# Reordering each engine's step in a fused normalise, project, convolve, scan and gate kernel

## The chip, the cores and the metric

The kernel runs on one core of one Trainium2 chip. The metric is device time in microseconds (us) of one execution, from the first to the last instruction of that core and what lies around them. The engines are named as in the profile: PE is TensorE (matmuls), DVE is VectorE, ACT is ScalarE, POOL is GpSimd, SP is SyncE, which here only issues transfers. SPq and ACTq rows are transfers issued by SP and ACT.

## What is computed

```
x: (8, 96, 96, 256) float32
h  = layernorm(x) * ln_g + ln_b
x_in, gate = split(h @ w_in + b_in)            # 256 -> 2 x 256 channels
gate = sigmoid(gate)
u  = silu(depthwise_conv3x3(x_in) + conv_b)
# two-way linear scans with decay a, along rows and along columns of each image
y  = 0.5 * (bid(rows of u) + bid(columns of u))
out = x + (y * gate) @ w_out + b_out
```

The sigmoid is computed as tanh of half its argument: y * sigmoid(v) is, up to a factor folded into `w_out`, y * (1 + tanh(v / 2)).

## The kernel before

An image has 9216 tokens. Tokens are cut into jobs of 384, so an image has 24 jobs. The scans work on one unit at a time: one image and one half (128) of the channels, so there are 16 units. After a prologue the program is written out as 16 **periods** n = 0 to 15, one for each unit, and each period has 12 **steps** s = 0 to 11. There is no loop at run time and no scheduler: each engine has its own instruction list, in the order in which its `step` function names things, and waits on semaphores.

In period n four stages run side by side.

- The **x job** (`gx`): a tile of x for a later image is normalised (`norm_x`, ACT, in place in `xa`), transposed on PE (`turn` into PSUM tile `ps_x`, line 589), scaled and copied to `xt_x` on ACT (line 787), projected on PE (`project`, line 595, again into `ps_x`), and copied on ACT to `xs` (line 823). The copy to `xs` raises `x_out`, and SP stores `xs` to DRAM for the convolution (line 355). Since `ps_x` holds both the transposed tile and the projection, the next x transposes wait for `x_out`.
- The **convolution** of the next unit: each step has two planes b = 0 and 1 (`conv_plane`, PE line 616, PSUM banks of `ps_c`) from the rows in `cb`, and ACT applies silu (line 742) into `slot`. In steps 7 to 11 ACT also copies the twelve row chunks of the unit, turned, to `u_col` (`copy_rows`, line 754): the dictionaries `EARLY` = {8: (1), 9: (3), 10: (6, 7), 11: (9, 10)} and `LATE` = {7: (0), 8: (2), 9: (4, 5), 10: (8), 11: (11)} say which chunk goes at which of two places of ACT's step.
- The **scans** of this unit on DVE: two pairs of forward and backward scans in each step (lines 1064 and 1083), with the additions of results between them. In the first half of the period (steps 0 to 5) the columns are scanned, in the second half the rows. Steps 6, 7 and 8 have additions with one turned operand (line 1101), which take 1.4 us each where others take 0.9.
- The **gate job** (`gg`, in periods 2 to 15) of the image scanned before: a tile of x is loaded again to one of three `xg` buffers, normalised to `xn_g` (`norm_g`, ACT line 719), transposed on PE into `ps_g` (line 589), copied to `xt_g` (ACT line 780), projected into `ps_g` (line 595), and tanh is applied (ACT line 805, in place in `ps_g`). DVE's `gate_values` (line 1131) makes `sg` = (tanh + 1) * `sg`, where `sg` came from DRAM with the scan's sums, and raises `y_done`. PE's `project_out` (lines 626 and 628) multiplies `sg` by `w_out` into `ps_o`, DVE adds the residual (`add_residual`, line 1125, one step later), and ACT stores the result (`store_out`, line 761).

DVE's step is: scan pair, `add_residual` of the last job, additions, scan pair, `gate_values`, layer norm statistics of x job gx + 2 (`stats`, lines 1041 and 1046), additions. POOL turns the statistics into the scale and shift of each token: four small operations (lines 906, 907, 911, 913), a copy to a ring (line 916, which raises `x_nums`), and a copy of an older entry of the ring for the gate job (line 926, `ln_gt`, which raises `ln_copied`). So the statistics that DVE makes in step s are used by ACT's `norm_x` in step s + 1, and the copy behind them in POOL's list by `norm_g` in the same ACT step. SP's list holds the loads of `cb`, `xa`, `xg`, `sg` and of the decay table `tab`, and the stores of `xs` and of the finished sums in `slot` (`store_sums`, line 482). The first `store_sums` of a period waits for `s_ready`, which DVE raises when the last additions of the period before are done (line 1199), and ACT's first silu of a period waits for that store (`s_stored0`), since it writes over `slot`.

## Time and profile before

| | us |
|---|---|
| median of 3 runs | 3006.23 (3004.13 to 3006.29) |
| the profiled execution | 2996.27 |
| its span, first to last instruction | 2994.5 |
| PE busy | 2764.9 (92%) |
| DVE busy | 2777.0 (93%) |
| ACT busy | 1867.2 (62%) |
| POOL busy | 1211.9 (40%) |
| granted PE clock, mean | 0.981 |

The profile lists the instructions of each engine with their start and duration, and, where an engine was idle before one, what released it. A matmul's end is modelled, so rows on PE are best read from start to start. Rows are merged where equal instructions follow each other (x6: six of them).

### The profile page before, as it was taken

Reading aid. Unit: us, or ns where it says so; the run is one execution under the profiler, and the core shown is the slowest. Engines: PE = TensorE matmul, PEld = TensorE weight load, DVE = VectorE, ACT = ScalarE, POOL = GpSimd, SP = SyncE. Lnnn points to the kernel's source line nnn. Section 1 sums busy time; section 2 is a strip of 40 time slices with the busy share of each in tenths; the row PEclk is TensorE's granted clock in tenths of the full one; section 3 lists DMA queues with packets and bytes.
Section 4 is the critical chain, followed back from the end, with each engine's and each line's share of the span. In section 5 each row is a group of like instructions: output and inputs, shape, how many; then the busy total and the mean of one; then the engine's idle time right before and its main releaser. Section 6 shows DMA issues by size and latency. Waiting matters only on the chain.

```text
span 2994.5 us, 48703 instructions
## 1 busy us (share of the span) xinstructions
PE 2764.9 (92%) x17480; PEld 1623.8 (54%) x17480; DVE 2777.0 (93%) x3280; ACT 1867.2 (62%) x3226; POOL 1211.9 (40%) x1157
## 2 busy tenths in 40 slices
PE   4887767999999999999999999999999999999869
PEld 3443323555556555555555555555655555555548
DVE  7549999999999999999999999999999999889995
ACT  5653536576666757667675766667575766758620
POOL 4325656353433535364453546355353433111100
PEclk9998897999999999999999999999999999999999
DMA  5977787989899898989989898998989899897767
GB/s 150 312 206 190 217 226 210 290 248 306 247 280 272 258 299 244 300 246 289 272 250 305 241 313 243 280 283 265 294 239 304 246 294 274 274 286 231 253 207 272
DMA packets 427952, 779.68 MB, mean 260 GB/s; under 512 B 42816, under 2 KB 282944, under 8 KB 427712
## 3 DMA queue, kind: packets, MB, share of 16 engines
q1 hardware_dynamic: 398832, 700.27, 80.8%
q10 hardware_dynamic: 28880, 76.30, 6.5%
q8 instruction: 140, 2.29, 0.3%
q14 instruction: 100, 0.82, 0.1%
HBM read 539.71 MB, written 236.72 MB: 259 GB/s over the span
## 4 chain that ended last, share of the span: by engine, by line
issue 43%; POOL 32%; PE 15%; DVE 7%; DMA 2%; ACT 1%; SPq 0%; POOLq 0%; ACTq 0%; DVEq 0%
POOL ln_x L911 10%; POOL lt L906 6%; POOL ln_x L913 6%; POOL lt L907 5%; PE ps_o L628 4%; PE ps_c L616 4%; POOL ln_gt L926 3%; PE ps_g L595 3%; PE ps_x L595 2%; POOL ln_ring L916 2%; PE ps_g L628 1%; DVE hs L1101 1%; DVE hs L1064 1%; DMA xg<-in_x_dram 1%; DVE hs L1083 1%
## 5 line engine op out<-in xcount | busy, mean ns | idle before, releaser
L616 PE MATMUL ps_c<-cb,wc 128*32 128x380 f32 (+1 forms) x9216 | 833.5, 498 | 23.3 <-ACT slot L742 16.6
L906 POOL TENSOR_SCALAR lt<-mv 128x3 f32<-128x3 f32 x192 | 212.3, 1106 | 1288.1 <-DVE mv L1046 1288.1
L595 PE MATMUL ps_x<-xt_x,w_in_sb 128*128 128x384 f32 x1616 | 575.6, 499 | 0.0
L628 PE MATMUL ps_o<-w_out_sb,sg 128*128 128x256 f32 x2016 | 538.7, 399 | 0.0
L616 PEld LDWEIGHTS ps_c<-cb,wc 128*32 128x32 f32 x9216 | 267.0, 111 | 474.5 <-issue 435.7
L595 PE MATMUL ps_g<-xt_g,w_in_sb 128*128 128x384 f32 x1344 | 478.4, 499 | 9.9 <-ACT xt_g L780 9.9
L628 PEld LDWEIGHTS ps_o<-w_out_sb,sg 128*128 128x128 f32 x2016 | 434.6, 256 | 72.0 <-issue 31.6
L595 PEld LDWEIGHTS ps_x<-xt_x,w_in_sb 128*128 128x128 f32 x1616 | 294.4, 191 | 272.7 <-issue 108.1
L719 ACT ACTIVATE xa<-xa,ln_x 128x256 f32<-128x256 f32 x606 | 320.0, 600 | 145.9 <-POOL ln_ring L916 145.8
L805 ACT ACTIVATE ps_g<-ps_g,more 128x384 f32<-128x384 f32 x336 | 172.9, 553 | 364.8 <-PE ps_g L595 364.8
L595 PEld LDWEIGHTS ps_g<-xt_g,w_in_sb 128*128 128x128 f32 x1344 | 241.5, 189 | 243.0 <-issue 95.2
L719 ACT ACTIVATE xn_g<-xg,ln_gt 128x256 f32<-128x256 f32 x504 | 266.5, 594 | 164.3 <-issue 161.6
L780 ACT ACTIVATE xt_g<-ps_g,cols 128x384 f32<-128x384 f32 x336 | 207.3, 668 | 243.8 <-PE ps_g L589 243.2
L911 POOL TENSOR_TENSOR ln_x<-lt,mhalf 128x3 f32<-128x3 f32 x192 | 350.0, 1823 | 16.4 <-ACT xa L719 0.4
L754 ACT ACTIVATE u_col<-slot 128x768 f32<-128x768 f32 x192 | 293.6, 1584 | 0.0
L1101 DVE TENSOR_TENSOR hs<-hs,u_col 128x768 f32<-128x768 f32 x192 | 280.7, 1509 | 0.0
L926 POOL COPY ln_gt<-ln_ring 128x6 f32<-128x6 f32 x168 | 128.9, 767 | 324.1 <-ACT xn_g L719 324.1
L742 ACT ACTIVATE slot<-ps_c,cols 128x384 f32<-128x384 f32 x384 | 222.1, 589 | 22.5 <-PE ps_c L616 14.9
L1131 DVE SCALAR_TENSOR_TENSOR sg<-ps_g,sg 128x768 f32<-128x768 f32 x168 | 159.8, 951 | 65.2 <-ACT ps_g L805 59.7
L787 ACT ACTIVATE xt_x<-ps_x,cols 128x384 f32<-128x384 f32 x328 | 202.3, 673 | 0.2
L1041 DVE BATCH_NORM_STATS2 bst<-xa 128x6 f32<-128x256 f32 x534 | 190.7, 415 | 6.4 <-DMA xa<-in_x_dram 6.4
L913 POOL TENSOR_TENSOR ln_x<-lt,ln_x 128x3 f32<-128x3 f32 x192 | 189.4, 986 | 15.0
(111 smaller groups left out, 3948.1 us busy)
## 6 DMA issues: line engine op xcount, KB each, us to landing
cb<-xin_scratch SPq DMA_DIRECT2D x768, 192.0 KB, 5.4
tab<-ratio_scratch SPq DMA_DIRECT2D x384, 384.0 KB, 5.6
xa<-in_x_dram SPq DMA_DIRECT2D x204, 384.0 KB, 5.0
xg<-in_x_dram SPq DMA_DIRECT2D x183, 384.0 KB, 6.4
xin_scratch<-xs SPq DMA_DIRECT2D x178, 384.0 KB, 5.8
out_dram<-xg ACTq DMA_DIRECT2D x169, 384.0 KB, 5.5
scan_scratch<-slot SPq DMA_DIRECT2D x84, 768.0 KB, 8.3
sg<-scan_scratch SPq DMA_DIRECT2D x168, 384.0 KB, 4.2
```

The lines of the kernel that those rows point to most:

```text
L595: ins = pe.matmul(ps_t[:, j, 0:JOB], w_in_sb[:, k, first + j * P:first + (j + 1) * P], src[:, k, :], start=(k == 0), stop=(k == KH - 1))
L616: ins = pe.matmul(acc[b][WIDE * g:WIDE * (g + 1), :, lo:hi], wc[:, j, g, dw + 1, b, :], cb[e][:, g, :, lo + dw:hi + dw], start=(dw == 0), ...
L628: ins = pe.matmul(o, parts[k].rearrange("c (p i) -> c i p", i=TILES)[:, t, :], w_out_sb[:, k, :], start=False, stop=(k == KH - 1))
L719: ins = act.activation(dst[:, t, :], src[:, t, :], ACT.Identity, bias=numbers[:, TILES + t:TILES + t + 1], scale=numbers[:, t:t + 1])
L742: ins = act.activation(slotc[j][:, bass.ds(s, 1), :, b, :].rearrange("p o m w -> p (o m) w"), acc[b][:, :, :], ACT.Silu, bias=cb_c[:, j:j ...
L754: act.activation(u_col[:, :, c * CR:(c + 1) * CR].rearrange("p w r -> p r w"), slot[j][:, c * CR:(c + 1) * CR, :], ACT.Copy).then_inc(ucol ...
L780: ins = act.activation(xt_g[:, k, :], ps_g[:, k, 0:JOB], ACT.Identity, bias=b_c[:, k:k + 1], scale=g_c[:, k:k + 1])
L906: pool.tensor_scalar(lt[:, 0, :], mv[:, :, 1], 1.0, LN_EPS, ALU.mult, ALU.add).then_inc(ln_step, 1)
L911: pool.tensor_tensor(ln_x[e][:, 0:TILES], lt[:, 0, :], mhalf[:, :], ALU.pow).then_inc(ln_step, 1)
L913: pool.tensor_tensor(ln_x[e][:, TILES:2 * TILES], lt[:, 1, :], ln_x[e][:, 0:TILES], ALU.mult).then_inc(ln_step, 1)
L926: pool.tensor_copy(ln_gt[:, :], ln_ring[:, g % RING, :]).then_inc(ln_copied, 1)
L1101: dve.tensor_tensor(rows, rows, turned, ALU.add).then_inc(u_col_read, 1)
```

## The change

On each of PE, ACT and SP the parts of a step come in another order, one of them moves to the next step, and the tanh has another destination.

- PE's step is now: x transposes, both convolution planes, gate transposes, output projection of the **last** step's job, x projection, gate projection. Behind the last period's steps stands one more output projection.
- ACT's step is now: tanh of the last step's gate job (`gate_tanh`), copy of the x transposes, `EARLY` copies, silu of both planes of this step, copy of the gate transposes, `norm_x`, `norm_g`, `store_out`, copy to `xs`, `LATE` copies. Before, the silu of plane 1 was done in the step after.
- tanh reads `ps_g` and writes `xt_g` in SBUF. DVE's `gate_values` reads `xt_g`. So PE's gate transposes wait for the tanh (`g_act`) and not for `y_done`, and ACT's copy of the gate transposes to `xt_g` waits for `y_done`.
- SP's step issues the loads of `xa` and `xg` and the store of `xs` ahead of `store_sums(0)` and of the load of `sg`; the load of `sg` still waits for the output projection of the job before.

```diff
@@ PE step
-                    if gate:
-                        pe.wait_ge(g_norm, finished(gg))
-                        pe.wait_ge(y_done, before(gg))
-                        turn(ps_g, xn_g, g_turned)
                     if x and has_x(n, s):
...
                     if conv:
                         conv_plane(n, 1 - par, s, e, 0)
-                    if conv and s == PER_UNIT - 1:
                         conv_plane(n, 1 - par, s, e, 1)
                     if gate:
-                        pe.wait_ge(g_evac, finished(gg))
-                        project(ps_g, xt_g, D, g_proj)
-                    if conv and s < PER_UNIT - 1:
-                        conv_plane(n, 1 - par, s, e, 1)
+                        pe.wait_ge(g_norm, finished(gg))
+                        pe.wait_ge(g_act, before(gg))
+                        turn(ps_g, xn_g, g_turned)
+                        if gg > 0:
+                            project_out(gg - 1, [sg[:, k, :] for k in range(KH)])
                     if x and has_x(n, s):
                         pe.wait_ge(x_evac, finished(gx))
                         pe.wait_ge(x_out, before(gx))
                         project(ps_x, xt_x, 0 if gx < JOBS else D, x_proj)
                     if gate:
-                        project_out(gg, [sg[:, k, :] for k in range(KH)])
+                        pe.wait_ge(g_evac, finished(gg))
+                        project(ps_g, xt_g, D, g_proj)
@@ ACT
+            def gate_tanh(g):
+
+                act.wait_ge(g_proj, finished(g))
+                for j in range(KH):
+                    ins = act.activation(xt_g[:, j, :], ps_g[:, j, 0:JOB], ACT.Tanh, bias=hbg_c[:, j:j + 1], scale=0.5)
+                ins.then_inc(g_act, 1)
@@ ACT step
+                    if gate and gg > 0:
+                        gate_tanh(gg - 1)
...
-                    if conv and s > 0:
-                        silu(n, 1 - par, s - 1, 1)
                     if conv:
                         for c in EARLY.get(s, ()):
                             copy_rows(n, 1 - par, c, scan)
-                    if conv and s == PER_UNIT - 1:
                         silu(n, 1 - par, s, 0)
                         silu(n, 1 - par, s, 1)
                     if gate:
+                        act.wait_ge(g_turned, finished(gg))
+                        act.wait_ge(y_done, before(gg))
...
                     if x and has_x(n, s, 1):
                         norm_x(gx + 1, 1 - e)
-                    if gate and not (static and n == 2 and fixed and s == 0):
-                        store_out(gg - 1, (s - 1) % 3)
                     if gate and gg + 1 < TAIL:
                         norm_g(n, s + 1)
+                    if gate and gg > 0:
+                        store_out(gg - 1, (s - 1) % 3)
@@ DVE
-                    dve.scalar_tensor_tensor(out=sg[:, :, :], in0=ps_g[:, :, 0:JOB], scalar=1.0, in1=sg[:, :, :],
+                    dve.scalar_tensor_tensor(out=sg[:, :, :], in0=xt_g[:, :, :], scalar=1.0, in1=sg[:, :, :],
```

On PE, in any step of periods 2 to 14, before (from the end of one step's output projection to the start of the next's):

```order
L628 MATMUL ps_o<-w_out_sb,sg 128x256 x2
L589 MATMUL ps_g<-ident,xn_g 128x128 x6
L589 MATMUL ps_x<-ident,xa 128x128 x6
L616 MATMUL ps_c<-cb,wc 32x384 x4
L616 MATMUL ps_c<-cb,wc 32x4x95 x8
L595 MATMUL ps_g<-xt_g,w_in_sb 128x384 x4
L616 MATMUL ps_c<-cb,wc 32x384 x4
L616 MATMUL ps_c<-cb,wc 32x4x95 x8
L595 MATMUL ps_x<-xt_x,w_in_sb 128x384 x4
L626 MATMUL ps_o<-bo,ones 128x256
```

And now:

```order
L628 MATMUL ps_o<-w_out_sb,sg 128x256 x2
L595 MATMUL ps_x<-xt_x,w_in_sb 128x384 x4
L595 MATMUL ps_g<-xt_g,w_in_sb 128x384 x4
L589 MATMUL ps_x<-ident,xa 128x128 x6
L616 MATMUL ps_c<-cb,wc 32x384 x4
L616 MATMUL ps_c<-cb,wc 32x4x95 x8
L616 MATMUL ps_c<-cb,wc 32x384 x4
L616 MATMUL ps_c<-cb,wc 32x4x95 x8
L589 MATMUL ps_g<-ident,xn_g 128x128 x6
L626 MATMUL ps_o<-bo,ones 128x256
```

The gate projection (`ps_g<-xt_g`) has moved from the middle of the step to its end, and the output projection stands behind the transposes of the next job.

On ACT, at the start of a period (step 0, behind the last `LATE` copy), with the semaphores that each row waits for, before:

```order
L780 ACTIVATE xt_g<-ps_g,cols 128x384 [waits g_proj,g_turned]
L780 ACTIVATE xt_g<-ps_g,cols 128x384
L787 ACTIVATE xt_x<-ps_x,cols 128x384 [waits x_proj,x_turned]
L787 ACTIVATE xt_x<-ps_x,cols 128x384
L805 ACTIVATE ps_g<-ps_g,more 128x384 [waits g_proj]
L805 ACTIVATE ps_g<-ps_g,more 128x384
L742 ACTIVATE slot<-ps_c,cols 128x4x96 [waits s_stored0,conv_done]
L719 ACTIVATE xa<-xa,ln_x 128x256 [waits x_nums]
```

And now:

```order
L761 ACTIVATE xt_g<-ps_g,more 128x384 [waits g_proj]
L761 ACTIVATE xt_g<-ps_g,more 128x384
L787 ACTIVATE xt_x<-ps_x,cols 128x384 [waits x_proj,x_turned]
L787 ACTIVATE xt_x<-ps_x,cols 128x384
L741 ACTIVATE slot<-ps_c,cols 128x4x96 [waits s_stored0,conv_done]
L741 ACTIVATE slot<-ps_c,cols 128x4x96 [waits conv_done]
L802 ACTIVATE xt_g<-ps_g,cols 128x384 [waits y_done,g_turned]
L802 ACTIVATE xt_g<-ps_g,cols 128x384
L718 ACTIVATE xa<-xa,ln_x 128x256 [waits x_nums]
```

The silu that waits for the store of the sums now stands ahead of the copy of the gate transposes (`xt_g<-ps_g,cols`), and the tanh (`xt_g<-ps_g,more`) is the first thing of the step.

On SP, at the start of an even period, before:

```order
L482 DMA scan_scratch<-slot 128x1536 [waits s_ready]
L520 DMA sg<-scan_scratch 128x2x384 [waits o_proj,s_stored0]
L386 DMA xa<-in_x_dram 128x768 [waits x_turned]
L355 DMA xin_scratch<-xs 512x1x192 [waits x_out]
L506 DMA tab<-ratio_scratch 128x768 [waits scan_b]
L391 DMA xg<-in_x_dram 128x768 [waits o_stored1]
```

And now:

```order
L386 DMA xa<-in_x_dram 128x768 [waits x_turned]
L355 DMA xin_scratch<-xs 512x1x192 [waits x_out]
L391 DMA xg<-in_x_dram 128x768 [waits o_stored1]
L482 DMA scan_scratch<-slot 128x1536 [waits s_ready]
L535 DMA sg<-scan_scratch 128x2x384 [waits o_proj,s_stored0]
L506 DMA tab<-ratio_scratch 128x768 [waits scan_b]
```

The tile loads and the store of `xs` no longer stand behind the wait for `s_ready`.

## Rows read from the trace of the kernel before

**Rows 1.** Timeline of PE, starts of period 2 and period 15 (start, duration, instruction, idle).
```profile
507.16 1.54 PE L589 MATMUL ps_g<-ident,xn_g 128*128 128x128 f32 x6 [11.68 <-ACT xn_g L719]
...
2759.39 0.82 PE L589 MATMUL ps_g<-ident,xn_g 128*128 128x128 f32 x6
```

**Rows 2.** Windows: period 7, busy time of PE, PEld, DVE, ACT, POOL; clock.
```profile
1377.58:1550.61 173.03, 169.72 (x1093) 100.15 (x1092) 168.24 (x196) 117.31 (x205) 80.00 (x73) 1.00 0.92 274
```

**Rows 3.** Timeline of PE, period 7, step 2 and the start of step 3.
```profile
1407.50 0.82 PE L589 MATMUL ps_g<-ident,xn_g 128*128 128x128 f32 x6
...
1410.96 2.85 PE L595 MATMUL ps_g<-xt_g,w_in_sb 128*128 128x384 f32 x8
1413.74 2.13 PE L616 MATMUL ps_c<-cb,wc 128*32 128x384 f32 x24
1415.80 2.85 PE L595 MATMUL ps_x<-xt_x,w_in_sb 128*128 128x384 f32 x8
1418.48 0.27 PE L626 MATMUL ps_o<-bo,ones 128*128 128x256 bf16 x1
...
1421.60 0.82 PE L589 MATMUL ps_g<-ident,xn_g 128*128 128x128 f32 x6
```

**Rows 4.** Timeline of ACT: tanh, x normalisation and xs copy of step 2; copies of step 9.
```profile
1413.85 0.56 ACT L805 ACTIVATE ps_g<-ps_g,more 128x384 f32<-128x384 f32 x1 [2.66 <-PE ps_g L595]
...
1415.26 1.58 ACT L719 ACTIVATE xa<-xa,ln_x 128x256 f32<-128x256 f32 x3
...
1418.69 1.05 ACT L823 ACTIVATE xs<-ps_x,cols 128x384 f32<-128x384 f32 x2 [0.22 <-PE ps_x L595]
...
1520.78 2.97 ACT L754 ACTIVATE u_col<-slot 128x768 f32<-128x768 f32 x2
```

**Rows 5.** Timeline of DVE, period 7, from gate_values of step 7 to that of step 8.
```profile
1486.98 0.93 DVE L1131 SCALAR_TENSOR_TENSOR sg<-ps_g,sg 128x768 f32<-128x768 f32 x1
...
1489.22 2.94 DVE L1101 TENSOR_TENSOR hs<-hs,u_col 128x768 f32<-128x768 f32 x2
...
1502.60 0.97 DVE L1131 SCALAR_TENSOR_TENSOR sg<-ps_g,sg 128x768 f32<-128x768 f32 x1
```

**Rows 6.** Timeline of POOL behind the statistics of that step 7, period 7.
```profile
1489.40 2.83 POOL L906 TENSOR_SCALAR lt<-mv 128x3 f32<-128x3 f32 x1 [9.10 <-DVE mv L1046]
...
1500.94 1.76 POOL L926 COPY ln_gt<-ln_ring 128x6 f32<-128x6 f32 x1
```

**Rows 7.** Timeline of POOL behind the statistics of step 7, period 5.
```profile
1141.26 1.39 POOL L906 TENSOR_SCALAR lt<-mv 128x3 f32<-128x3 f32 x1 [2.36 <-DVE mv L1046]
...
1147.64 0.19 POOL L926 COPY ln_gt<-ln_ring 128x6 f32<-128x6 f32 x1
```

**Rows 8.** Timeline of POOL behind the statistics of step 1, period 7.
```profile
1403.27 0.87 POOL L906 TENSOR_SCALAR lt<-mv 128x3 f32<-128x3 f32 x1 [8.57 <-DVE mv L1046]
...
1408.63 0.19 POOL L926 COPY ln_gt<-ln_ring 128x6 f32<-128x6 f32 x1
```

**Rows 9.** Timeline of DVE, end of period 7: gate_values of step 11 and s_ready.
```profile
1546.19 0.96 DVE L1131 SCALAR_TENSOR_TENSOR sg<-ps_g,sg 128x768 f32<-128x768 f32 x1 [1.01 <-ACT ps_g L805]
...
1552.07 0.06 DVE L1199 MEMSET state<- 128x2 f32 x1
```

**Rows 10.** Timeline of SP, starts of periods 6 and 8: sums stored, then sg loaded.
```profile
1204.05 0.34 SPq L482 DMA_DIRECT2D scan_scratch<-slot  x1
1207.32 0.38 SPq L520 DMA_DIRECT2D sg<-scan_scratch  x1
...
1552.15 0.34 SPq L482 DMA_DIRECT2D scan_scratch<-slot  x1
1557.37 0.38 SPq L520 DMA_DIRECT2D sg<-scan_scratch  x1
```

**Rows 11.** The page's transfers: KB each, median us from issue to landing.
```profile
xg<-in_x_dram SPq DMA_DIRECT2D x183, 384.0 KB, 6.4
```

**Rows 12.** Timeline of PE, period 0: two convolution planes, run soon behind an idle stretch.
```profile
225.17 5.74 PE L616 MATMUL ps_c<-cb,wc 128*32 128x384 f32 x48
```

More of the change, by code:

```diff
@@ L512, in step @@
                         load_conv_input(s, e)
+                    if x and has_x(n, s, 2):
+                        g = x_job(n, s)
+                        wait_alone(sp, x_turned, finished(g))
+                        load_x(g + 2, e)
+                    if x and has_x(n, s, -1) and not (static and n == 0 and s == 0):
+                        if s == 0:
+                            store_conv_input(sp, n - 1, 1 - par, PER_UNIT - 1)
+                        else:
+                            store_conv_input(sp, n, par, s - 1)
+                    if gate:
+                        g = g_job(n, s) + 1
+                        if not static or n > 2 or s > 1:
+                            wait_alone(sp, o_stored[(s + 1) % 3], ((n - 2) * (PER_UNIT // 3) + (s + 1) // 3) * 16)
+                        load_xg(g, (s + 1) % 3)
                     if storing and s == 0:
@@ L638, in step @@
                     gx, gg = x_job(n, s), g_job(n, s)
-                    if gate:
-                        pe.wait_ge(g_norm, finished(gg))
-                        pe.wait_ge(y_done, before(gg))
-                        turn(ps_g, xn_g, g_turned)
                     if x and has_x(n, s):
@@ L663, in step @@
                     if gate:
-                        project_out(gg, [sg[:, k, :] for k in range(KH)])
+                        pe.wait_ge(g_evac, finished(gg))
+                        project(ps_g, xt_g, D, g_proj)
                 run_steps(step)
+                if n == UNITS - 1:
+                    project_out(TAIL - 1, [sg[:, k, :] for k in range(KH)])
             def tail():
@@ L773, in step @@
                 def step(s, e):
-                    fixed = isinstance(s, int)
                     gx, gg = x_job(n, s), g_job(n, s)
-                    if gate:
-                        act.wait_ge(g_turned, finished(gg))
-                        act.wait_ge(g_proj, before(gg))
-                        for k in range(KH):
-                            ins = act.activation(xt_g[:, k, :], ps_g[:, k, 0:JOB], ACT.Identity,
-                                                 bias=b_c[:, k:k + 1], scale=g_c[:, k:k + 1])
-                        ins.then_inc(g_evac, 1)
+                    if gate and gg > 0:
+                        gate_tanh(gg - 1)
                     if x and has_x(n, s):
@@ L789, in step @@
                         ins.then_inc(x_evac, 1)
-                    if conv and s == HALF and (not static or n >= 1):
+                    if conv and s == HALF and n >= 1:
                         for r in range(PIECES // 2, PIECES):
-                            wait_alone(act, s_stored[r], n * 16)
-                    if conv and s > 0:
-                        silu(n, 1 - par, s - 1, 1)
+                            act.wait_ge(s_stored[r], n * 16)
                     if conv:
@@ L801, in step @@
                     if gate:
-                        act.wait_ge(g_proj, finished(gg))
-                        for j in range(KH):
-                            ins = act.activation(ps_g[:, j, 0:JOB], ps_g[:, j, 0:JOB], ACT.Tanh,
-                                                 bias=hbg_c[:, j:j + 1], scale=0.5)
-                        ins.then_inc(g_act, 1)
-                    if conv and s < PER_UNIT - 1:
-                        silu(n, 1 - par, s, 0)
+                        act.wait_ge(g_turned, finished(gg))
+                        act.wait_ge(y_done, before(gg))
+                        for k in range(KH):
+                            ins = act.activation(xt_g[:, k, :], ps_g[:, k, 0:JOB], ACT.Identity,
+                                                 bias=b_c[:, k:k + 1], scale=g_c[:, k:k + 1])
+                        ins.then_inc(g_evac, 1)
                     if x and has_x(n, s, 1):
                         norm_x(gx + 1, 1 - e)
-                    if gate and not (static and n == 2 and fixed and s == 0):
-                        store_out(gg - 1, (s - 1) % 3)
                     if gate and gg + 1 < TAIL:
                         norm_g(n, s + 1)
+                    if gate and gg > 0:
+                        store_out(gg - 1, (s - 1) % 3)
                     if x and has_x(n, s):
@@ L833, in tail @@
             def tail():
+                gate_tanh(TAIL - 1)
                 store_out(TAIL - 1, 2)
```

13 lines of the change are left out of this document (removed).

## The prediction, made before the changed kernel was run

> **What bounds the kernel now.** I first compared busy times by stretch. In period 7 PE is busy 169.7 us and DVE 168.2 us of 173.0 [rows 2]: two engines are nearly full, so what counts is how they are coupled. Next I read PE's timeline. A step without a wait takes 1421.60 - 1407.50 = 14.10 us, start to start [rows 3], so twelve take 169.1, PE's floor. The 13 periods from 2 to 14 take 2759.39 - 507.16 = 2252 us [rows 1], 173.2 each, against 13 x 169.1 = 2198. So PE as it is can give back at most 54 us.
>
> I take the time t within a PE step from [rows 3]. Before, the gate projection ends at t = 6.24 (1413.74), the tanh starts there and takes 1.1 [rows 4], and DVE's gate_values can start at 7.4. The output projection at t = 10.98 (1418.48) needs its result. So DVE may stand anywhere in a window of some 2.4 us against PE.
>
> **PE and the tanh.** No instruction of the 14.10 us is taken away. In the new order, with the same durations, PE's step reads: x transposes 0 to 0.7, both planes to 4.8, gate transposes to 5.5, output projection of the last job to 8.6, x projection to 11.3, gate projection to 14.1. The tanh starts at 14.1 and ends at 15.3, so gate_values of that step can start no earlier than 15.4, against 7.4 before. Its result is due at 14.1 + 5.5 = 19.6, so this window is 19.6 - 1.0 - 15.4 = 3.2 us wide, 0.8 wider than before. But **DVE is moved 8 us later against PE**, and with it everything that starts from DVE: the statistics, POOL's numbers, the norms. The destination of the tanh is worth nothing either way: ACT is busy 117 of 173 us [rows 2], and gate_values reads as many elements as before.
>
> **The chain from DVE back to PE.** Let g be the start of gate_values in step s. Its statistics start POOL at g + 2.4 (1486.98 to 1489.40) [rows 5, 6]. Where POOL ends with the copy for norm_g, ACT's norm_g (1.5 us start to start, as the x norm [rows 4]), then the copy to xs (1.05 [rows 4]) must follow, since ACT works in order, and PE's x transposes of step s + 2 wait for that copy. Three cases of POOL:
> - Beside ordinary additions of DVE: 1403.27 to x_nums at about 1408.7, 5.4 us [rows 8]. Then norm_x 1.5, norm_g 1.5, xs 1.05: PE may start at g + 12.0.
> - Beside the turned additions of steps 6 to 8 (line 1101), in the good case: 1141.26 to 1147.7, 6.4 us [rows 7]. PE may start at g + 13.05.
> - In the same steps, in the bad case, POOL's operations each wait for the end of a DVE instruction, and the last copy ends at 1502.70, 15.7 us behind g [rows 6], when DVE is already at its next gate_values (1502.60, [rows 5]). PE may start at g + 15.7 + 1.5 + 1.05 + 0.1 = g + 18.4.
>
> Of the 33 such statistics (periods 2 to 12, steps 6, 7, 8) 23 are of the bad kind and 10 of the good; [rows 6, 7] are one of each. Later periods have no statistics there. Before, g was 7.4 at the earliest, and the step after the next starts at 28.2: up to g = 9.8 even the bad case fitted. After, g is at least 15.4. The good case gives 28.4, 0.3 too late. **The bad case gives 33.8 in place of 28.2.** DVE does not make up for it, since its next gate_values waits for the tanh, which waits for that PE step's start: 5.4 us are lost each time (18.4 - 13.05). 23 x 5.4 = **124 us**, between 0 and 33 x 5.4 = 178.
>
> On POOL's delay, the Trainium skill (GPSIMD Engine Reference, section Specifications) says that GpSimd's SBUF interfaces are shared with VectorE, with contention when the DVE instruction has two SBUF inputs. By that rule the trace agrees for line 1101, where, with DVE's instruction from 1489.22 beside it [rows 5], POOL's first operation takes 2.83 us against 0.87 [rows 6, 8]; and the changed gate_values, which now has both inputs in SBUF, becomes such an instruction too. That would hold POOL only where its last copy still runs, and the sum would stay as it is within 0.9 us each time, 21 us at most.
>
> **The late copies.** The LATE chunk copies follow xs in ACT's list, 1.5 us each (2.97 for two [rows 4]), and the tanh now stands behind them. Before it stood in mid-step and they were hidden in the wait for the next transposes. In steps 7, 8, 10 and 11 gate_values start at 2.7 and not 1.3 behind the start of the next PE step, in step 9 (two copies) at 4.2. With the good POOL case, step by step: step 7 starts at its pace plus 0.3; steps 8 and 9 take 13.05 + 2.7 = 15.75, so 1.65 too long each; step 10 takes 4.15 + 12.0 = 16.1, 2.0 too long; step 11 takes 2.7 + 12.0 = 14.7, 0.5 too long. That is 6.1 us a period for periods 2 to 12, 67 us, and some 2 for periods 13 and 14.
>
> **The start of a period.** ACT's first silu waits for the store of the sums. Before, the store started at 1.5 into PE's step, and the silu stood behind the tanh at 7.3: hidden. Now gate_values of step 11 starts at 2.7 of the new step 0, and s_ready comes 5.9 later (1546.19 to 1552.07 [rows 9]), at 8.6. The store lands in 3.3 to 5.2 us (1204.05 to 1207.32, 1552.15 to 1557.37 [rows 10]); with 4.0 the silu starts at 12.6. Queued behind it on ACT: two silus 1.1, copy of the gate transposes 1.2, norm_x 1.5, norm_g 1.5, xs 1.05. That is 18.95, and PE, whose gate projection waits for the third of these and whose next transposes wait for the last, starts step 1 then: 4.9 us late. Twelve starts (periods 3 to 14): **59 us**, 49 to 73 by the ends of the store.
>
> A wait for SP is not among the terms. The load of xg lands 6.4 us after issue [rows 11] and now goes out about 3.3 us behind DVE's second scan pair, ahead of the waits for the output projection and for s_ready: norm_g could start 9.7 us behind, xs done at 12.5, less than the 13.05 that POOL needs. If it takes over 7 us in the crowded stretches, it is late next. The load of sg waits for the output projection at 8.6 and needs 4 us; it is due at 15.4.
>
> **The clock** can add a little. PE will be idle some 5 us at a time, and soon behind an idle stretch two planes took 5.74 us [rows 12] where they take 2 x 2.1 at full pace [rows 3]. In steps 7 to 9 this lies inside PE's own wait. At a period's start it can lengthen the gate projection and what follows: 0 to 1.7 us each, I take 0.5, so 6 us.
>
> **The sum.** 2198 + 124 + 67 + 2 + 59 + 6 = 2456 us for periods 2 to 14, against 2252: **+204 us**. Prologue, periods 0, 1 and 15 and the tail are bound by DVE or do not hold the changed order, and I leave them. The profiled execution took 2996.3, so about 3200 for its like; the median of the runs shown lies 10 higher, and I forecast from it: 3006 + 204 = 3210.
>
> **Rivals.**
> - POOL is mostly in the good case, because DVE now starts behind other waits. That nothing but chance seems to choose between 23 and 10 of equal sequences speaks for it; that the sequence behind the statistics is unchanged speaks against. 3210 - 124 = 3086 us.
> - **Faster.** The norms and the copy to xs are done before PE wants them, because DVE's later place is met by a shorter POOL chain. It decides whether xs is ready by g + 12.8. Then only old waits change: the window 0.8 us wider gives 13 x 0.8 = 10 us at least, all waits of PE gone give 54 at most; the middle is 32, so 2974. Against it stands ACT's fixed order and [rows 6].
> - Only the store at the period's start and the copies bite, half as hard, and 54 us of old waits are gone: 2198 + 64 - 2252 = +10, no change within a few us.
> - Worse: all 33 bad, the long store, a low clock over each stall: 3210 + 54 + 14 + 14 = 3292.
>
> **Chances.** Forecast with its spread 0.68, POOL good 0.15, worse 0.07, faster 0.06, no change 0.04. A measurement of this kernel tells 0.2% (6 us). So slower by more 0.91, within 0.02, faster 0.07. The range takes in the POOL case and the worse case with some margin: 3060 to 3300.
>
> **What would show it.** Right: PE waits for ACT's xs (line 818) or its x norm at the x transposes, 5 to 6 us long in steps 8 to 10 and at step 1; DVE waits before gate_values for the tanh by about 4 us in steps 7 to 9; POOL's bad case still 15.7 us behind g; the gate projection waits for ACT at each period's start; steps 2 to 6 at 14.1. Wrong: steps 8 to 10 near 14.1, or PE waiting for y_done as the main thing, or for cb or xg.

## The result, and the profile of the changed kernel

| | before | changed |
|---|---|---|
| median, us | 3003.39 (6 runs, 2998.82 to 3006.29) | 3256.73 (6 runs, 3236.56 to 3273.09) |
| span of the profiled execution | 2994.5 | 3255.1 |
| periods 2 to 14, between the x transposes of their first steps | 2251.5 | 2513.3 |
| mean step time in periods 3 to 12, steps 0 to 5 | 16.0 14.5 14.1 14.1 14.1 14.1 | 20.3 13.7 15.0 14.4 16.5 15.0 |
| steps 6 to 11 | 14.1 14.1 14.7 15.6 14.2 14.2 | 14.7 19.0 16.6 19.2 15.9 15.1 |

The ratio is 1.0844, with a 95% interval of 1.0819 to 1.0868: the changed kernel is 253 us slower, where I forecast 204 (3210, range 3060 to 3300). All of it lies in periods 2 to 14: they take 2513.3 - 2251.5 = 262 us more, and the two profiled executions differ by 261.

The page of the changed kernel: busy time of each engine, and its longest waits by the view of waits (engine and tile, what released it; total us, times, longest). Before, the first row of PE's list was the wait for the normalised x tiles ahead of period 2 (103.6 us; it's the second row here), and no wait for xs was over 1 us in total.

```profile
PE 2801.8 (86%) x17480; PEld 1683.3 (52%) x17480; DVE 2786.5 (86%) x3280; ACT 1882.6 (58%) x3226; POOL 1156.7 (36%) x1157
```
```profile
PE ps_x L589 <- ACT xs L818: 202.3, 81, 7.0
PE ps_g L589 <- ACT xa L718: 115.0, 29, 18.8
PE ps_g L595 <- ACT xt_g L802: 55.7, 13, 5.6
...
DVE sg L1127 <- ACT xt_g L761: 282.7, 113, 11.4
```

PE's share fell from 92 to 86%. It now waits for ACT's copy to xs at 81 x transposes, 202 us, and at the gate projection of 13 period starts, 56 us. DVE waits 283 us in front of gate_values for the tanh, which before cost it 59.7 in 70 waits.

**POOL's bad case, period 8.** PE's timeline from step 7 to step 8, which answers to [rows 3]:

```profile
1771.15 0.85 PE L589 MATMUL ps_x<-ident,xa 128*128 128x128 f32 x6 [0.59 <-ACT xs L818]
...
1782.30 2.74 PE L595 MATMUL ps_g<-xt_g,w_in_sb 128*128 128x384 f32 x8
1790.42 1.51 PE L589 MATMUL ps_x<-ident,xa 128*128 128x128 f32 x6 [5.37 <-ACT xs L818]
```

DVE and POOL in the same stretch, which answer to [rows 5] and [rows 6]:

```profile
1771.97 0.96 DVE L1127 SCALAR_TENSOR_TENSOR sg<-xt_g,sg 128x768 f32<-128x768 f32 x1 [0.71 <-ACT xt_g L761]
...
1774.26 2.94 DVE L1097 TENSOR_TENSOR hs<-hs,u_col 128x768 f32<-128x768 f32 x2
...
1792.53 0.96 DVE L1127 SCALAR_TENSOR_TENSOR sg<-xt_g,sg 128x768 f32<-128x768 f32 x1 [4.79 <-ACT xt_g L761]
```
```profile
1774.43 2.83 POOL L902 TENSOR_SCALAR lt<-mv 128x3 f32<-128x3 f32 x1 [7.47 <-DVE mv L1042]
...
1785.96 1.76 POOL L922 COPY ln_gt<-ln_ring 128x6 f32<-128x6 f32 x1
```

And ACT:

```profile
1786.05 1.58 ACT L718 ACTIVATE xa<-xa,ln_x 128x256 f32<-128x256 f32 x3 [8.00 <-POOL ln_ring L912]
...
1789.25 1.03 ACT L818 ACTIVATE xs<-ps_x,cols 128x384 f32<-128x384 f32 x2
1790.17 1.51 ACT L753 ACTIVATE u_col<-slot 128x768 f32<-128x768 f32 x1
1791.49 1.00 ACT L761 ACTIVATE xt_g<-ps_g,more 128x384 f32<-128x384 f32 x2
```

This is the whole loop in one place. gate_values starts at 1771.97. POOL's last copy ends at 1787.72, 15.75 us behind it, as in [rows 6]. Norms and xs follow, and PE starts its step at 1790.42, 18.45 behind gate_values (forecast 18.4) and 19.27 behind its last step. PE had been done at about 1785. Then ACT does a late copy and the tanh, and DVE's next gate_values starts at 1792.53, 20.6 behind the last one, 4.79 of them idle. The bad case (POOL's copy over 13 us behind the statistics, where the others take 6.6 to 7.6) came in 18 of 33: step 6, 9 of 11; step 7, 2; step 8, 7. The texts written ahead of runs 5 and 11 count 19. Steps 7, 8 and 9 take the loss of each. In the mean of all 33, PE's next step starts 18.5 us behind gate_values in a bad case and 13.9 in a good one, so a bad case costs 4.6 us, where 5.4 was forecast.

**The start of a period, period 8.** SP, ACT and PE, which answer to [rows 10] and [rows 4]:

```profile
1672.25 0.33 SPq L482 DMA_DIRECT2D scan_scratch<-slot  x1
1677.47 0.38 SPq L535 DMA_DIRECT2D sg<-scan_scratch  x1
```
```profile
1677.53 0.58 ACT L741 ACTIVATE slot<-ps_c,cols 128x384 f32<-128x384 f32 x1 [10.15 <-DMA scan_scratch<-slot]
...
1678.47 1.23 ACT L802 ACTIVATE xt_g<-ps_g,cols 128x384 f32<-128x384 f32 x2
...
1682.54 1.04 ACT L818 ACTIVATE xs<-ps_x,cols 128x384 f32<-128x384 f32 x2
```
```profile
1664.14 0.85 PE L589 MATMUL ps_x<-ident,xa 128*128 128x128 f32 x6 [1.74 <-ACT xs L818]
...
1672.72 2.74 PE L595 MATMUL ps_x<-xt_x,w_in_sb 128*128 128x384 f32 x8
1679.76 4.54 PE L595 MATMUL ps_g<-xt_g,w_in_sb 128*128 128x384 f32 x8 [4.29 <-ACT xt_g L802]
1684.14 0.82 PE L589 MATMUL ps_x<-ident,xa 128*128 128x128 f32 x6
```

The step began at 1664.14. The store of the sums leaves at 8.1, the silu is held for 10.15 us until 13.4, and the copy of the gate transposes stands behind it. PE's gate projection comes 4.29 us late and then takes 4.54 us and not 2.74, since the granted clock has fallen behind the idle stretch: it is 1.00 while PE is busy from 1664.14 to 1674.00, and 0.61 in the mean from 1679.76 to 1684.14. Step 1 starts at 20.0; I had 18.95 and 0.5 for the clock. The link that ended last is not the one I had named: the copy to xs is done at 19.4, and PE goes from the slow gate projection to the x transposes without a wait. That holds in all of periods 3 to 13: xs is done at 19.6 in the mean and step 1 starts at 20.3.

**A wait that I had priced at nothing: step 4.** SP, then ACT, then PE:

```profile
1727.70 2.02 SPq L398 DMA_DIRECT2D cb<-xin_scratch  x4
...
1730.81 0.69 SPq L391 DMA_DIRECT2D xg<-in_x_dram  x1
```
```profile
1740.05 0.60 ACT L718 ACTIVATE xn_g<-xg,ln_gt 128x256 f32<-128x256 f32 x1 [2.90 <-issue]
...
1741.54 1.03 ACT L818 ACTIVATE xs<-ps_x,cols 128x384 f32<-128x384 f32 x2
```
```profile
1742.71 0.85 PE L589 MATMUL ps_x<-ident,xa 128*128 128x128 f32 x6 [1.85 <-ACT xs L818]
```

xg is issued right behind four loads of cb, one of xa and the store of xs, and ACT can use it only 9.2 us later. norm_g waits 2.90 us and starts within 0.1 us of its landing, xs stands behind norm_g, and PE waits for xs. In periods 3 to 12 norm_g waits like this in step 3 (2.9 us in the mean) and step 4 (3.5), each time until xg has landed. No turned addition and no late copy is near.

### The profile page after: what moved, and what is told of

The parts are those of the page before. It is cut to its first block, busy times and chain, and to the rows that moved or that the text cites. A ratio compares the mean times of both kernels' runs of the same rounds, so it can differ in the third digit from the quotient of the medians.

```text
span 3255.1 us, 48703 instructions
## 1 busy us (share of the span) xinstructions
PE 2801.8 (86%) x17480; PEld 1683.3 (52%) x17480; DVE 2786.5 (86%) x3280; ACT 1882.6 (58%) x3226; POOL 1156.7 (36%) x1157
## 4 chain that ended last, share of the span: by engine, by line
issue 54%; POOL 32%; PE 6%; DVE 5%; ACT 1%; DMA 1%; SPq 1%; POOLq 0%; ACTq 0%; DVEq 0%
POOL ln_x L907 11%; POOL lt L902 6%; POOL ln_x L909 5%; POOL lt L903 5%; POOL ln_gt L922 3%; PE ps_o L628 2%; POOL ln_ring L912 2%; PE ps_g L628 1%; PE ps_c L616 1%; DVE hs L1097 1%; DVE hs L1060 1%; DVE hs L1079 1%; PE ps_g L595 0%; DMA xg<-in_x_dram 0%; DVE slot L1099 0%
## 5 line engine op out<-in xcount | busy, mean ns | idle before, releaser
L595 PE MATMUL ps_x<-xt_x,w_in_sb 128*128 128x384 f32 x1616 | 559.6, 490 | 0.4 <-ACT xt_x L787 0.4
L595 PE MATMUL ps_g<-xt_g,w_in_sb 128*128 128x384 f32 x1344 | 487.5, 508 | 55.7 <-ACT xt_g L802 55.7
L616 PEld LDWEIGHTS ps_c<-cb,wc 128*32 128x32 f32 x9216 | 293.1, 116 | 464.4 <-issue 459.2
L1127 DVE SCALAR_TENSOR_TENSOR sg<-xt_g,sg 128x768 f32<-128x768 f32 x168 | 160.7, 956 | 286.9 <-ACT xt_g L761 282.7
L595 PEld LDWEIGHTS ps_x<-xt_x,w_in_sb 128*128 128x128 f32 x1616 | 305.3, 191 | 181.8 <-issue 15.4
L595 PEld LDWEIGHTS ps_g<-xt_g,w_in_sb 128*128 128x128 f32 x1344 | 265.8, 199 | 249.1 <-ACT xt_g L802 63.7
L589 PE MATMUL ps_x<-ident,xa 128*128 128x128 f32 x984 | 151.4, 295 | 219.6 <-ACT xs L818 202.3
L589 PEld LDWEIGHTS ps_x<-ident,xa 128*128 128x128 f32 x984 | 120.1, 151 | 301.8 <-issue 295.4
L922 POOL COPY ln_gt<-ln_ring 128x6 f32<-128x6 f32 x168 | 106.6, 635 | 345.4 <-ACT xn_g L718 345.3
L761 ACT ACTIVATE xt_g<-ps_g,more 128x384 f32<-128x384 f32 x336 | 173.4, 569 | 59.6 <-PE ps_g L595 58.8
```

Of the source, the lines that this page charges most:

```text
L589: ins = pe.transpose(ps_t[:, k, 0:JOB].rearrange("c (p i) -> c i p", i=TILES)[:, t, :], src[:, t, k * P:(k + 1) * P], ident[:, :])
L595: ins = pe.matmul(ps_t[:, j, 0:JOB], w_in_sb[:, k, first + j * P:first + (j + 1) * P], src[:, k, :], start=(k == 0), stop=(k == KH - 1))
L616: ins = pe.matmul(acc[b][WIDE * g:WIDE * (g + 1), :, lo:hi], wc[:, j, g, dw + 1, b, :], cb[e][:, g, :, lo + dw:hi + dw], start=(dw == 0), ...
L922: pool.tensor_copy(ln_gt[:, :], ln_ring[:, g % RING, :]).then_inc(ln_copied, 1)
```

## The experiments

Three explanations were put up. **A**: ACT's in-order list and POOL close a loop with PE, as forecast. **B**: the loss is in transfers that land late. **C**: it is in PE's slow clock behind idle stretches. All runs are medians of 4 executions, where nothing else is said, beside runs of the kernel before on the same chip (2999.3 to 3000.5 us). The changed kernel itself was timed beside 3003.4. With the intervals of the ratios, a gain against it is known to about 18 us in runs 1 and 2 and to 11 to 13 us in the others.

**1. The first silus of a period put last in step 0.**

```diff
                     if conv:
                         for c in EARLY.get(s, ()):
                             copy_rows(n, 1 - par, c, scan)
+                    if conv and not (gate and s == 0):
                         silu(n, 1 - par, s, 0)
                         silu(n, 1 - par, s, 1)
...
                         ins.then_inc(x_out, 1)
+                    if conv and gate and s == 0:
+                        silu(n, 1 - par, s, 0)
+                        silu(n, 1 - par, s, 1)
```

> The changed kernel with one part undone: in step 0 of each gated period ACT does the two silus (and with the first the wait for the store of the sums) last, behind the copy to xs, not ahead of the copy of the gate transposes. Theory A (loss comes from ACT's in-order list): step 0 takes 20.3 us in the mean now, of which the store's wait and what is queued behind it make all above 14; with the wait at the end it takes 14 to 15, so 12 starts x 5.5 = 66 us are won, 3257 -> about 3190. Rival B (loss comes from transfers that land late, xg above all): the store still stands where it did on SP and what follows it still lands late; step 0 stays above 18 and the time within 15 us of 3257. Rival C (slow PE clock behind each idle stretch): gives back only with the idle time itself, so like A here.

Measured: 3214.5 us, ratio 1.0692 (1.0643 to 1.0740), 42 us less than the changed kernel. Step 0 fell from 20.3 to 14.6, as A had it. But step 1 rose from 13.7 to 16.8. In periods 3 to 13 ACT waits there 1.6 to 3.5 us before norm_g, each time until xg has landed, and xs stands behind it. In 4 of these 11 periods DVE also waits in front of gate_values for sg, whose load stands behind the same store on SP. Period 8 has both:

```profile
1669.17 0.96 DVE L1131 SCALAR_TENSOR_TENSOR sg<-xt_g,sg 128x768 f32<-128x768 f32 x1 [1.89 <-DMA sg<-scan_scratch]
```
```profile
1672.41 0.67 SPq L391 DMA_DIRECT2D xg<-in_x_dram  x1
```
```profile
1680.27 0.60 ACT L718 ACTIVATE xn_g<-xg,ln_gt 128x256 f32<-128x256 f32 x1 [1.60 <-issue]
```

So the place of the silu is shown as the cause of step 0, and half of what it gives is lost in step 1, mostly to xg. A is right on step 0, and B on what is met next.

**2. The late copies put behind the tanh.**

```diff
                         gate_tanh(gg - 1)
+                    while held:
+                        copy_rows(*held.pop(0))
...
                         for c in LATE.get(s, ()):
-                            copy_rows(n, 1 - par, c, scan)
+                            held.append((n, 1 - par, c, scan))
```

> The changed kernel, with the LATE chunk copies of a step put behind the tanh at the start of the next step. Theory A: gate_values starts 1.3 and not 2.7 (4.2 in step 9) behind the PE step in the steps that follow a late copy, five a period; that shortens each loop of gate_values, POOL, norms, xs, PE step, tanh by 1.5 us where it is the bound, and ACT itself bounds step 10 at about 14.8: 5 us a period, 60 us in all, about 3195. Rival B (late xg loads): copies are beside the point, within 10 us of 3257.

Measured: 3225.6 us, ratio 1.0743 (1.0687 to 1.0799), 31 us less, half of the expectation. Its trace had 20 bad cases in 33 and the changed kernel's 18; at 4.6 us each that is 9 of the 29 us that are missing. DVE's wait for the tanh fell from 283 to 226 us. The direction is A's, the size is less than A's.

**3. norm_g one step later.**

```diff
                         ins.then_inc(x_evac, 1)
+                    if gate and gg > 0:
+                        norm_g(n, s)
...
-                    if gate and gg + 1 < TAIL:
-                        norm_g(n, s + 1)
```

> The changed kernel, with norm_g taken out of the chain from POOL to xs: ACT does it one step later, behind the copy of the x transposes, and PE's gate transposes at 4.8 need it then. Theory A: 1.5 us off every loop bounded by POOL (steps 6 to 11), so 6 x 1.5 = 9 us a period; in steps 2 to 5, which take 15.0, 14.4, 16.5 and 15.0 in place of 13.7 to 14.1 because norm_g waits for xg with xs behind it, the excess of about 5 us a period goes too. 12 x 14 = 168, less what DVE then bounds: about 3110. Rival B, xg landing late as the only cause of the loss: steps 2 to 5 as A, but steps 6 to 11 and step 0 unchanged, 12 x 5 = 60: 3195. Rival C (clock): under 30 us.

Measured: 3162.7 us, ratio 1.0541 (1.0515 to 1.0566), 94 us less. Steps 1 to 6 now take 13.8, 13.7, 13.8, 14.5, 14.1 and 13.7: with xs no longer behind norm_g, the late xg costs nearly nothing. Summed over steps 2 to 5 that is 4.8 us a period. Steps 7 to 9 gave 1.6 and not 4.5, with 21 bad cases in 33 and not 18. The whole gain is 53 us short of the 147 expected. A and B both have a part in it: the late transfer and the list that passes it on to PE.

**4. xg loaded first.** On SP, the load of xg (with its wait for the buffer) ahead of the loads of cb and xa and of the store of xs.

```diff
+                    if gate:
+                        g = g_job(n, s) + 1
+                        if not static or n > 2 or s > 1:
+                            wait_alone(sp, o_stored[(s + 1) % 3], ((n - 2) * (PER_UNIT // 3) + (s + 1) // 3) * 16)
+                        load_xg(g, (s + 1) % 3)
                     if conv and s < PER_UNIT - 1 or s == PER_UNIT - 1 and (not static or n <= UNITS - 3):
                         load_conv_input(s, e)
```

> The changed kernel with one move on SP: the load of xg goes out ahead of the loads of cb and xa and of the store of xs. It is issued about 3 us sooner, if its buffer's store has landed. Rival B: the late xg is the bound of steps 2 to 5 and 9 to 11, so those shrink by their excess over 13.8, about 5 us a period in steps 2 to 5 and 2 in the others, 80 us: 3175. Theory A with xg as one term: steps 2 to 5 only, 50 us: 3205; steps 7 to 9 stay at 19, 16.6 and 19.

Measured: 3205.1 us, ratio 1.0687 (1.0660 to 1.0713), 52 us less, as A had it. xg lands 4.6 us after issue in the median in place of 7.1, and step 4 fell from 16.5 to 14.7, while steps 7 to 9 stayed at 17.6, 18.7 and 18.8. Part of the gain was given to another transfer: ACT waits 105 us in all for the store of xs, which now stands behind xg (10.6 in the changed kernel).

```profile
ACT xs L818 <- DMA xin_scratch<-xs: 105.1, 71, 3.5
```

So B's mechanism is real where I had put a zero. By this run it is worth about 50 us, a fifth of the loss.

**5 and 6. The turned additions made plain, in the changed kernel and in the one before.**

```diff
-                    turned = u_col[:, :, c * CR:(c + 1) * CR].rearrange("p w h -> p h w")
+                    turned = rows
```

> The changed kernel, with the 12 additions of line 1097 in a period (steps 6 to 9, one operand turned) made plain: hs + hs in place of hs + turned u_col. The column sums are left out of the result, so the output is not the reference's; the count of instructions and transfers stays. Theory A with POOL's bad case as its largest term: a plain addition takes 0.9 and not 1.4 us, and beside plain additions POOL's numbers take 5.4 us and never 13.4, so the 19 bad cases of the changed kernel (5.4 us each, 103) go, and the good ones shorten by 1: about 3140. To be read against the same edit in the kernel before. Rival B: 3250.

> Control for the last one: the kernel before with the same plain additions (hs + hs; the column sums are left out of the result). Theory A: POOL's bad case is hidden in this kernel, and DVE gets 12 x 0.5 = 6 us a period less; PE's waits of 2.1 us a period in steps 8 and 9 go, PE's floor stays: 3003 - 25 = 2978. If instead the plain additions gave as much here as in the changed kernel, POOL would not be the cause there.

Measured: changed kernel 3089.6 us, ratio 1.0301 (1.0283 to 1.0318), 167 less; kernel before 2950.7, ratio 0.9840 (0.9818 to 0.9861), 50 less. In both, the column sums are left out of the result. POOL's copy ends 5.5 to 5.8 us behind the statistics in all 33 cases. Both gains are larger than expected, where I had 3140 and 2978. The edit gives DVE less work in both kernels, in periods 0 and 1 too, where 12 additions each are made and gate jobs are not. What it gives the changed kernel beyond that is 167 - 50 = **117 us**, against 97 for 18 bad cases of 5.4 us and 16 for the 15 good ones by the forecast's loop. (In periods 2 to 14 alone it is 151 - 29 = 122.) The subtraction takes for granted that the lighter additions help DVE as much in the changed kernel, where DVE often waits, as in the one before; no run shows this. If they help it less, POOL's part is larger than 117. Steps 7, 8 and 9 fell from 19.0, 16.6 and 19.2 to 14.4, 14.3 and 14.9; step 0 stayed at 20.3, and steps 2 to 5 lost 1.4 us a period together.

**7. The tanh in place again.**

```diff
-                    ins = act.activation(xt_g[:, j, :], ps_g[:, j, 0:JOB], ACT.Tanh, ...)
+                    ins = act.activation(ps_g[:, j, 0:JOB], ps_g[:, j, 0:JOB], ACT.Tanh, ...)
...
-                        pe.wait_ge(g_act, before(gg))
+                        pe.wait_ge(y_done, before(gg))
...
-                        act.wait_ge(y_done, before(gg))
+                        act.wait_ge(g_proj, before(gg))
...
-                    dve.scalar_tensor_tensor(out=sg[:, :, :], in0=xt_g[:, :, :], scalar=1.0, in1=sg[:, :, :],
+                    dve.scalar_tensor_tensor(out=sg[:, :, :], in0=ps_g[:, :, 0:JOB], scalar=1.0, in1=sg[:, :, :],
```

> The changed kernel with the destination undone: tanh in place in ps_g, gate_values reads ps_g, and PE's gate transposes wait for y_done again. Theory A: the destination is worth nothing by itself (tanh 569 against 553 ns, gate_values 956 against 951 ns), but PE's transposes at 4.8 now need gate_values, which ends at 2.3 (3.7 to 5.2 behind a late copy): within 15 us of 3257, slower rather than faster. A rival that the SBUF destination costs (a DVE instruction with two SBUF inputs that blocks POOL) expects 20 us less.

Measured: 3263.2 us, ratio 1.0872 (1.0836 to 1.0908), against 1.0844 (1.0819 to 1.0868): no difference that can be told, as forecast. Its trace had 23 bad cases against 18, which is 23 us at 4.6 each, so the destination's own worth is not known closer than some 25 us.

**8. Moves 1, 2 and 3 together** (the three diffs above).

> The changed kernel with all three moves on ACT: first silus last in step 0, late copies behind the tanh, norm_g one step later. Theory A: nothing but DVE's 169.7 us and PE's 12 x 13.7 = 164.4 us of a period bound the steps, except POOL's bad case, whose loop is now POOL 14.1, x norm 1.5, xs 1.05, tanh 1.3 behind gate_values = 18.0, against DVE's 15.6, so 2.4 us for each of some 20 cases. 13 x 170.5 + 48 = 2265 for periods 2 to 14, against 2252 before: about 3010, as fast as the kernel before or slightly slower or faster. Rival B or C: transfers or the clock still cost, 3080 or more.

Measured: 3089.2 us, ratio 1.0302 (1.0274 to 1.0330), 168 less. The sum of the three alone is 42 + 31 + 94 = 167, closer than their intervals let one expect. Steps 7, 8 and 9 still take 15.9, 16.9 and 17.3, with 15 bad cases. The expectation of 3010 was 79 too low: I had priced a bad case at 2.4 us in this kernel, and had left out that sg and xs are waited for (DVE 43 us for sg, ACT 121 us for the store of xs).

**9. The same with the plain additions.**

> The kernel of the three moves on ACT (3089 us) with the plain additions as well (hs + hs; the column sums are left out of the result). In it steps 7 to 9 still take 15.9, 16.9 and 17.3 us, and POOL's bad case comes in 16 of 33. Theory A: with plain additions POOL never takes over 5.5 us, so steps 7 to 9 fall to 14 or less and DVE has 6 us a period less to do: periods of 168 to 171, 3089 - 110 = about 2980, near the kernel before with the same edit (2951). If transfers or the clock were what is left, it would stay over 3040.

Measured: 2984.8 us, ratio 0.9938 (0.9920 to 0.9956), 104 less than run 8, and 34 above the kernel before with the same edit (2950.7). With POOL's delay gone and ACT's list mended, 34 us (1.2%) are left of the new order's loss.

**10. SP's order alone, in the kernel before.** The diff is SP's part of the change: the loads of xa and xg and the store of xs ahead of `store_sums(0)` and of the load of sg.

> One part of the change alone: the kernel before with SP's new order (loads of xa and xg and store of xs ahead of the first store of the sums and of the load of sg). Gain: steps 0 and 1 of a period take 16.4 and 14.5 in the kernel before and 14.1 is PE's pace, partly because xg is issued late in step 0; at most 12 x 2.7 = 32 us. Cost: the load of sg now leaves at about 3.3 of PE's step, not at 0.2, and lands 4 us later at 7.4, just when gate_values may start. Theory A: between -25 and +10, most likely -15: 2985. A rival in which SP's order is itself the loss of the whole change would show +100 or more here.

Measured: 3064.5 us, ratio 1.0209 (1.0196 to 1.0222), 64 us **slower**. My expectation of 15 less missed. The view of waits, DVE:

```profile
DVE sg L1131 <- DMA sg<-scan_scratch: 126.5, 74, 9.7
```

sg now goes out behind xa, xs and xg, and in one step of period 7 (PE starts it at 1427.47) it is issued 3.1 us into PE's step and used 7.3 us later, when DVE has stood idle for 0.75 us:

```profile
1429.94 0.62 SPq L391 DMA_DIRECT2D xg<-in_x_dram  x1
1430.61 0.88 SPq L535 DMA_DIRECT2D sg<-scan_scratch  x1
```

In the kernel before, sg is due at 7.4 and issued at 0.2. In the changed kernel it is due at about 15 and issued at 8.7, and DVE waits for it 2.2 us in all. So this part of the change is a loss in the old order, and the wait that makes it one is not among the changed kernel's. What SP's order is worth in the changed kernel is not shown: no run put SP's old order there.

**11. The statistics ahead of gate_values.** DVE's `stats` and `gate_values` change places.

```diff
-                    if gate:
-                        gate_values(gg)
                     if x and gx + 2 < JOBS:
                         stats(gx + 2, e, pair_of(x_job, n, s, e) + 1)
+                    if gate:
+                        gate_values(gg)
```

> The changed kernel with one move on DVE: the statistics ahead of gate_values, so POOL's chain no longer waits for the tanh. Theory A says that the loss in steps 6 to 9 is a loop (gate_values, statistics, POOL, x norm, gate norm, xs, PE's next step, tanh, gate_values). Opened there, POOL starts 0.9 us sooner in any case, and by DVE's whole wait for the tanh (283 us in 113 waits) where DVE waits: a bad case behind a bad case then costs 2 us and not 5.4. 50 to 100 us won: about 3180. If POOL's delay alone counted and not the loop, 0.9 x 33 = 30 us: 3227.

Measured: 3125.2 us, ratio 1.0416 (1.0403 to 1.0430), 132 less than the changed kernel, where 50 to 100 were expected, from two calls that change places. The reason is not quite the one I had expected. DVE and POOL in step 7 of one period of this run:

```profile
1741.36 0.93 DVE L1127 SCALAR_TENSOR_TENSOR sg<-xt_g,sg 128x768 f32<-128x768 f32 x1
1742.20 2.96 DVE L1097 TENSOR_TENSOR hs<-hs,u_col 128x768 f32<-128x768 f32 x2
```
```profile
1741.54 0.81 POOL L902 TENSOR_SCALAR lt<-mv 128x3 f32<-128x3 f32 x1 [8.49 <-DVE mv L1042]
1742.42 1.37 POOL L903 TENSOR_SCALAR lt<-mv 128x3 f32<-128x3 f32 x1
...
1748.54 0.19 POOL L922 COPY ln_gt<-ln_ring 128x6 f32<-128x6 f32 x1
```

POOL's first operation now starts beside gate_values and ends with it, 0.81 us long, and the whole chain takes 7.3 us. The bad case, 13.4, came in none of 33. A period takes 12.4 us less, and 9.8 of them are in steps 7 to 9 (13.9, 15.6 and 15.5 in place of 19.0, 16.6 and 19.2). That is 108 us for 11 periods, against 83 to 97 for 18 bad cases of 4.6 to 5.4. Another 1.6 us a period came in step 4, where no turned addition is near. DVE's wait for the tanh fell from 283 to 117 us. So the run shows again what the bad case costs; it doesn't separate the opening of the loop from its disappearance.

**12. Moves 1, 2, 3 and 11 together.**

> The statistics ahead of gate_values together with the three moves on ACT (3089 us). Theory A: every link of the loop is opened or shortened, the bad case puts PE's step at DVE's second scan pair + 1.4 + 13.4 + 1.5 + 1.05 + 0.2 = 17.6 behind, with DVE's own pace of 15.7 in steps 7 to 9 the bound and only the first bad case of a period still felt (2 us): about 2265 - 30 for periods 2 to 14, 2990 to 3020 for the kernel, level with or slightly better than the kernel before. Rival: as much is left as before this edit, 3070 or more, if PE's waits in steps 7 to 9 have another cause than POOL behind a waiting DVE.

Measured: 3016.7 us (10 runs), ratio 1.0042 (1.0029 to 1.0055). That is 240 us less than the changed kernel, and still 0.4% slower than the kernel before, inside the 2990 to 3020 expected. No version with the whole computation was faster than the kernel before.

## Why the prediction held, and where it was off

- **PE's floor and the shift of DVE by 8 us: right.** gate_values follows PE's next step and not the middle of its own. PE's own pace turned out shorter than I took: 13.7 us in step 1, where nothing holds it, and not 14.1. Two planes and two projections back to back go out faster: 3.98 us for both planes (1771.92 to 1775.90) and not 2 x 2.06, and 2.58 from the x to the gate projection and not 2.7. The changed order does save PE 0.4 us a step; the changed kernel can use it in step 1 only.
- **POOL's bad case as the largest term: right, and too large.** 124 us were forecast with 23 cases of 5.4. The trace has 18 of 4.6, which is 83, and runs 5 and 6 together give 117 for all of POOL's delay, good cases included. The loop's 18.4 us were measured as 18.5. The cost is smaller because a good case also takes longer than its 13.05 us, 13.9 in the mean. The rate of bad cases was a guess: 18 against 23, and 21, 20, 21 and 15 in runs 1, 2, 3 and 8. By step it changed: before, step 7 was the worst (10 of 11), after it is the best (2). What decides it was not found. In the rows shown, POOL's first operation takes 2.83 us in the bad case, 1.39 in the good one [rows 6, 7]: in the bad case it ends with the second of two turned additions of 1.4 us, not with the first.
- **The start of a period: right in what holds ACT, 9 to 15 us short, and wrong in its last link.** 59 + 6 us were forecast. Step 0 takes 20.3 against 14.1, 12 x 6.2 = 74. The silu starts 5.4 us behind the store's issue in the mean of periods 3 to 13, up to 6.6, where the sum had 4.0 and a range to 5.2; it's the largest part of what was missing. The forecast let PE wait for xs at step 1. It doesn't: the gate projection, 1.8 us longer at the lower clock, ends later than xs by 0.8 us in the mean.
- **The late copies: right in direction.** Steps 10 and 11 took 15.9 and 15.1 against 16.1 and 14.7 forecast, though in step 11 norm_g also waits for xg, 1.2 us in the mean. Run 2 gave 31 us for moving them against a term of 67. A moved copy may stand in the way of other work of ACT; that was not tested.
- **The step that failed: "A wait for SP is not among the terms".** It took xg's landing as 6.4 us, the median of [rows 11], and named 7 us as the point from which it would be late. The changed order itself moved it past that point: xg is issued in one bunch with cb, xa and xs, the median is 7.1 us, 9.5 in step 4, and 9.2 in the step shown. Steps 2 to 5 take 15.0, 14.4, 16.5 and 15.0, which is 4.5 us a period over 14.1 and, for 12 or 13 periods, 54 to 59 us. Run 3 took 4.8 us a period out of these four steps and run 4 took 2.7.
- **The sum.** It came to 2456 us for periods 2 to 14, and 2513 were measured. The missing 57 us look like the xg term alone, but that is luck in part, since other terms missed both ways. In us a period over 14.1 a step, forecast and then measured: steps 7 to 9, 14.9 and 12.5; steps 10 and 11, 2.5 and 2.8; step 0, 5.4 and 6.2; steps 2 to 5, 0 and 4.5; steps 1 and 6 together, 0 and 0.2.
- **The clock (C): a small part where it could be read.** Behind the idle stretch of the bad case, PE idle for 5.4 us, the next PE step is busy from end to end and long. The windows view of the whole step and of its first part, with PE's busy time and, third from the end, the granted clock:

```profile
1790.42:1806.97 16.55, 16.55 (x91) 9.57 (x92) 13.37 (x15) 12.37 (x19) 6.21 (x6) 0.82 0.73 215
```
```profile
1790.42:1796.40 5.98, 5.98 (x38) 2.58 (x42) 3.77 (x9) 5.05 (x7) 1.34 (x1) 0.50 1.06 289
```

  The first 6 us run at the lower of the two levels, 0.50 of full speed or 1.2 GHz, and the rest at 1.00: 16.55 us for work of 13.7. The forecast said that this lies inside PE's own wait. It does when a bad case follows a bad case (19 us); behind a single one, with 15.7 as the loop's pace, 0.9 us shows. No run takes the clock away and leaves the rest, so its whole part in the 253 us is not shown.
- **GpSimd's shared ports.** The forecast's sentence from the Trainium skill (GPSIMD Engine Reference, Specifications) names instructions with two SBUF inputs. Run 11 puts POOL's first operation beside gate_values, which is now such an instruction, and it ends with it after 0.81 us. Where DVE stands idle, the same operation of that run takes 0.20 us:

```profile
610.82 0.20 POOL L902 TENSOR_SCALAR lt<-mv 128x3 f32<-128x3 f32 x1 [5.78 <-DVE mv L1042]
```

  In the sense of waiting for the instruction's end the trace agrees; but a short instruction there helps POOL, since the long wait beside the turned additions is missed.
- **The rivals.** "POOL mostly in the good case" (3086) did not come about, with 18 bad cases of 33. That the changed kernel takes 3090 without the turned additions does not confirm its price, since that edit also makes DVE's work lighter. "Faster" was wrong because PE's step started only at g + 18.5 in a bad case and g + 13.9 in a good one, not at g + 12.8. "Worse" (3292) is 35 us off, the forecast (3210) 47: of its three conditions the slow store and the low clock came about, and all 33 bad did not.

## What to carry to other kernels

When a step is turned round, write down for each pair of engines how far one now stands behind the other, and then follow every chain that starts from the engine that was moved back. A delay that was hidden by 2.4 us of slack (gate_values at 7.4, the bad case fitting up to 9.8) is paid nearly in full, and on an engine that works in order everything queued behind it is paid as well. A transfer's median time to landing belongs to the order that it was measured in: if the change bunches issues, price it by its slow cases. Check also which link of the chain ends last: at a period's start it was a matmul group at the lower clock and not the copy that had been followed. And one instruction's place can decide how another engine gets on: two DVE calls changing places gave half of the loss back.

## What the runs showed that was not expected

- POOL's four small operations and two copies take 5.5 us beside plain additions of DVE, and 6.6 to 7.6 or 13.4 beside additions with a turned operand, with nothing between in the changed kernel; beside gate_values and then turned additions they take 7.2 to 7.8 in most of runs 11 and 12, and never over 7.8.
- PE's step, with the same matmuls, takes 14.10 us in one order and 13.7 in another. Why was not tested.
- SP's new order alone costs the kernel before 64 us, though it holds the same transfers: a load that was due 7.2 us after its issue was moved 2.9 us back behind three others.
